# A feed-forward, attention, feed-forward block on one core: attention scores from three bf16 parts instead of two rounded fp32 parts, with four small pieces of work moved

## The chip, the cores and the metric

The kernel runs on one core of one Trainium2 chip. A core has a matrix engine (TensorE, PE in the profile; its weight loads stand apart as PEld), a vector engine (DVE), an activation engine (ACT), a general engine (POOL) and a queue that issues transfers (SP). Each works through its own list of instructions in order and waits on semaphores that the others raise. The metric is the time of the whole program on the device, in microseconds (us). Lower is better.

## The reference, cut to what matters

```python
# x: 8 batches x 256 tokens x 256 features, fp32
x = x + 0.5 * ffn(layernorm(x))          # hidden width 2048, 4-bit weights with scales
x = x + attention(layernorm(x))          # 16 heads of 16, causal, bias linear in position
x = x + 0.5 * ffn(layernorm(x))          # the same weights again

def ffn(y):                              # Wg, Wu, Wd unpacked from codes and scales
    return (gelu_tanh(y @ Wg.T) * (y @ Wu.T)) @ Wd.T

def attention(y):
    q, k, v = split_heads(y @ Wqkv.T + b_qkv)
    s = q @ k.T / 4 + bias               # masked above the diagonal
    return merge_heads(softmax(s) @ v) @ Wout.T + b_out
```

## The kernel before, in words

All arithmetic has to come out near fp32, and TensorE is fast on narrower operands. So each fp32 operand is kept as a rounded high part and a remainder ("low" part), and a product is three passes: high by high, high by low, low by high. The queries and keys are treated the same way, but their parts are stacked along the contraction: per head, 16 rows each for (high, high, low) of the queries against (high, low, high) of the keys, 2 rows for the position bias, and 2 rows for the negative row maximum. That makes 50 rows for the first scores and 52 for the second. Heads come in pairs. Head `a=0` of a pair lies on partitions 0 to 51 and head `a=1` on 64 to 115, so the two use different halves of the array.

The 2048 tokens are cut into 4 tiles of 512. A tile passes the feed-forward layer twice, which gives 8 passes `f` of 16 hidden blocks `n` (128 blocks `N` in all). The program is a list of steps `c` from -4 to 11. A step holds 8 hidden blocks in four stages `u`, each of two blocks `n0` and `n0+1`. In steps 0 to 7 the attention of batch `c` is threaded between the hidden blocks of other tiles. On PE a stage reads: `gate(n0)`, `scores`, `up(n0)`, a projection or transposition, `down(n0-1)`, `scores`, `gate(n0+1)`, `up(n0+1)`, two `values`, `scores_t`, `down(n0)`, another small piece, `scores_t`. The order on every engine is written out by hand; there is no planner.

The attention of a batch goes: `normalise_att` (DVE) writes `yn`; `transpose_att` (PE, stage 1); `qk_project` for queries (`t=0`, stage 3 two steps ahead) and keys (`t=1`, stage 0 one step ahead) into the PSUM bank `MISC`; `qk_high` (ACT) and `qk_low` (DVE) write the two parts to `HL`; `stack_rows` (SP) carries them into the stacks `QS` and `KS`. `scores` makes the scores once so that `maxima` (DVE) can find each row's maximum. `negative_max` (DVE) splits its negative, `transpose_max` (PE), `max_copy` (ACT) and `max_rows` (SP) put it into `QS`. `scores_t` makes the transposed scores with the maximum subtracted, `exps` and `p_high` (ACT) and `p_low` (DVE and POOL) make the two parts of the probabilities, and `values` multiplies by V. `context` (DVE) adds the three V parts, takes the reciprocal of the row sum, and writes `cx`; `transpose_ctx` and `out_project` follow in stage 2 of the next step. `stats`, `inv_std`, `normalise` and `transpose_y` do the layer norm of the next feed-forward pass in odd steps; `y_high` and `y_low` split its transposed result.

Three waits matter here. `context(c, 0)` stands in stage 1 on DVE and writes the `cx` that `transpose_ctx(c-1)`, in stage 2 on PE, must have read, so it waits with `dve.wait_ge(ct_ready, c)`; the hidden block's low part, `inter_low`, is queued behind it. `transpose_att` waits for `yn_a`. `gate` of a block waits for `gelu` of the block before (`pe.wait_ge(gelu_done, N)`), `up` for `inter`, and `down` for both halves `ih` (ACT, `inter_high`) and `il` (DVE, `inter_low`).

Of the kernel before, what the change touches and what calls it, by code (L numbers as in the profile page):

```python
# [21 lines left out]
P = 128  # L22
# [25 lines left out]
def macaron_kernel(nc, x, gate_pk, gate_sc, up_pk, up_sc, down_pk, down_sc, wqkv, bqk, bv, wout, bout, aux, out):  # L48
    ctx = ExitStack()
    with ctx:  # L50
# [42 lines left out]
        mx = sb("mx", [P, 2, 2, 2, HALF], F32)  # L93
        NM = sb("NM", [P, 2, 2, 2, 2, HALF], F32)
# [5 lines left out]
        HL = sb("HL", [P, 2, 2, S], F32R)  # L100
# [4 lines left out]
        auxr, _ = place("auxr", [P, S], F32R, e)  # L105
# [5 lines left out]
        MT = sb("MT", [16, S], F32R)  # L111
# [3 lines left out]
        QS, e = place("QS", [P, 2, PAIRS, S], F32R, region)  # L115
        KS, end = place("KS", [P, 2, PAIRS, S], F32R, e)
# [52 lines left out]
        qk_hi = sem("qk_hi")  # L169
        qk_lo = sem("qk_lo")  # L170
# [66 lines left out]
        def _(sp):  # L237
            xv = x.rearrange("b (s p) d -> p (b s) d", p=P)
            ov = out.rearrange("b (s p) d -> p (b s) d", p=P)
            for r, (w, c) in enumerate(ROUNDS):  # L240
# [11 lines left out]
                if r == 4:  # L252
                    sp.dma_start(wqs[:], wqkv).then_inc(wa_in, 16)
                    sp.dma_start(wos[:], wout).then_inc(wa_in, 16)
                    sp.dma_start(bqk_sb[:], bqk).then_inc(wa_in, 16)
                    sp.dma_start(bv_sb[:], bv.partition_broadcast(P)).then_inc(wa_in, 16)
                    sp.dma_start(bo_sb[:], bout.partition_broadcast(P)).then_inc(wa_in, 16)
                    sp.dma_start(auxs[:], aux.rearrange("r h s -> (r h) s")).then_inc(wa_in, 16)
# [4 lines left out]
            for a in range(2):  # L263
                for b in range(2):
                    sp.dma_start(KS[64 * a + 48:64 * a + 52, b].bitcast(F32),
                                 auxr[32 * a:32 * a + 32].bitcast(F32)).then_inc(aux_st, 16)
                    sp.dma_start(QS[64 * a + 48:64 * a + 50, b].bitcast(F32),
                                 auxr[64 + 16 * a:80 + 16 * a].bitcast(F32)).then_inc(aux_st, 16)

            def stack_rows(j, t):  # L270
                for part, done in ((0, qk_hi), (1, qk_lo)):
                    sp.wait_ge(done, 2 * (2 * j + t) + 2)
                    for g, which in enumerate(((0, 0, 1), (0, 1, 0))[t]):
                        for a in range(2):
                            if which == part:
                                row = 64 * a + HD * g
                                sp.dma_start((QS, KS)[t][row:row + HD, j % 2].bitcast(F32),
                                             HL[:, a, part, :].bitcast(F32)).then_inc(stk[t], 16)

            def max_rows(c, hf):  # L280
                sp.wait_ge(mt_copied, 2 * c + hf + 1)
                for a in range(2):
                    sp.dma_start(QS[64 * a + 50:64 * a + 52, c % 2, HALF * hf:HALF * hf + HALF, :].bitcast(F32),
                                 MT[8 * a:8 * a + 8, :].bitcast(F32)).then_inc(m_rows, 16)

# [101 lines left out]
        def _(act):  # L387
# [24 lines left out]
            def qk_high(j, t):  # L412
# [3 lines left out]
                for a in range(2):  # L416
                    act.wait_ge(qk_ready, 2 * q + 2)
                    act.activation(HL[:, a, 0, :], ps[:, MISC, S * a:S * a + S], ACT.Identity,
                                   bias=bqk_s[:, 2 * t + a:2 * t + a + 1]).then_inc(qk_hi, 1)

# [12 lines left out]
            def max_copy(c, hf):  # L433
                k = 2 * c + hf
                act.wait_ge(mt_ready, k + 1)
                if k > 0:
                    act.wait_ge(m_rows, 32 * k)
                act.activation(MT[:], ps[0:16, MISC, 0:S], ACT.Copy).then_inc(mt_copied, 1)

# [28 lines left out]
            for c in STEPS:  # L468
                f, odd = tile_of(c), c % 2
                for u in range(4):  # L470
# [36 lines left out]
                    if batch(c):  # L507
                        exps(c, 2 * u + 1)
                        p_high(c, 2 * u + 1)
                    if f == 0 and odd and u == 2:  # L510
# [4 lines left out]
                        act.activation(auxr[:], auxs[:], ACT.Copy).then_inc(wa_hi, 1)  # L515

        @block.vector
        def _(dve):
# [90 lines left out]
            def qk_low(j, t):  # L609
                q = 2 * j + t  # L610
                for a in range(2):
                    dve.wait_ge(qk_hi, 2 * q + 2)
                    dve.scalar_tensor_tensor(out=HL[:, a, 1, :], in0=ps[:, MISC, S * a:S * a + S],
                                             scalar=bqk_s[:, 2 * t + a:2 * t + a + 1], in1=HL[:, a, 0, :].bitcast(F32),
                                             op0=ALU.add, op1=ALU.subtract).then_inc(qk_lo, 1)
# [8 lines left out]
            def maxima(c, p):  # L624
                hf, pp = p // HALF, p % HALF
                dve.wait_ge(s_ready, 8 * c + p + 1)
                dve.tensor_reduce(mx[:, hf, 1, :, pp], ps[:, SCORE:SCORE + 2, 0:256], AX.X, ALU.max)  # L627
                dve.tensor_reduce(mx[:, hf, 0, :, pp], ps[:, SCORE:SCORE + 2, 256:384], AX.X, ALU.max).then_inc(mx_done, 1)

            def negative_max(c, hf):  # L630
                dve.wait_ge(mx_done, 8 * c + 4 * hf + 4)
                if c > 0:
                    dve.wait_ge(mt_ready, 2 * (c - 1) + hf + 1)
                dve.tensor_scalar(NM[:, hf, :, :, 0, :].bitcast(F32R), mx[:, hf], -1.0, None, ALU.mult).then_inc(nm_done, 1)
                dve.wait_ge(nm_done, 4 * c + 2 * hf + 1)
                dve.scalar_tensor_tensor(out=NM[:, hf, :, :, 1, :].bitcast(F32R), in0=mx[:, hf], scalar=-1.0,
                                         in1=NM[:, hf, :, :, 0, :], op0=ALU.mult, op1=ALU.subtract).then_inc(nm_done, 1)

# [7 lines left out]
            def context(c, qq):  # L646
                k = QUARTERS * c + qq
                dve.wait_ge(pv_done, 2 * k + 2)
                o = ps[:, VALUE, 0:8 * VP].rearrange("p (g v) -> p g v", v=VP)
# [422 lines left out]
```

## Time and profile before

| what | value |
| --- | --- |
| median of 3 runs | 767.25 us (766.0 to 767.82) |
| the profiled execution: its time | 767.6 us |
| its span, first to last instruction | 765.8 us |
| PE busy | 721.6 us, 94% of the span |
| DVE / ACT / POOL busy | 57% / 54% / 18% |
| share of the chain that ended last: PE / DVE / ACT / DMA | 83% / 11% / 2% / 1% |

A PE matmul's printed duration is from its start to its modelled end, and matmuls overlap in the pipeline. What a matmul costs is therefore read from the distance between starts. Rows that merge several instructions give the first one's start, the time from there to the last one's end, and their number (x6).

### The profile page before, as it was taken

What the parts mean: (1) busy time and instruction counts of PE and PEld (TensorE: products, weight loads), DVE (VectorE), ACT (ScalarE), POOL (GpSimd) and SP (SyncE); (2) the same over time, 40 slices, a digit from 0 to 9 for tenths busy, and PEclk for the clock granted to TensorE, in tenths of its full rate; (3) what the DMA queues carried; (4) which work ended last, traced back from release to release, by engine and by line L of the source; (5) the groups of instructions that cost most, each with busy time, mean ns of one, the idle gap of its engine ahead of it and who ended that gap; (6) DMA issues with size and microseconds to landing.
All of it is one profiled execution on the core that took longest, in us unless ns stands there. A gap on an engine that the chain in (4) does not pass through costs nothing.

```text
span 765.8 us, 13062 instructions
## 1 busy us (share of the span) xinstructions
PE 721.6 (94%) x5152; PEld 610.3 (80%) x5152; DVE 436.7 (57%) x861; ACT 415.0 (54%) x606; POOL 138.2 (18%) x126
## 2 busy tenths in 40 slices
PE   2898899999999999999899999999999999999997
PEld 1677788888788788788788788788788888888886
DVE  7788743565655666565666565666556453344333
ACT  2444433324777677677677677677676762223331
POOL 4434200110213213113213113212221110000000
PEclk9999999999999999999999999999999999999999
DMA  6421001402303203203203204103300000000000
GB/s 219 158 83 56 6 7 31 52 1 43 44 2 60 26 2 58 28 1 63 24 1 59 27 1 65 22 1 62 52 2 1 2 29 1 0 1 28 1 1 27
DMA packets 23011, 25.80 MB, mean 34 GB/s; under 512 B 2408, under 2 KB 19624, under 8 KB 22952
## 3 DMA queue, kind: packets, MB, share of 16 engines
q1 hardware_dynamic: 22952, 24.98, 16.7%
q8 instruction: 41, 0.67, 0.4%
q14 instruction: 18, 0.15, 0.1%
HBM read 9.83 MB, written 2.10 MB: 16 GB/s over the span
## 4 chain that ended last, share of the span: by engine, by line
PE 83%; DVE 11%; issue 2%; ACT 2%; DMA 1%; POOL 1%; DVEq 0%; SPq 0%
PE ps L759 43%; PE ps L795 7%; PE ps L798 7%; PE ps L797 7%; PE ps L901 3%; PE ps L896 3%; PE ps L921 3%; PE ps L862 2%; PE ps L857 2%; DVE dT L577 2%; DVE T L594 2%; PE ps L944 2%; DVE il L598 2%; PE ps L838 2%; DVE yn L563 1%
## 5 line engine op out<-in xcount | busy, mean ns | idle before, releaser
L759 PE MATMUL ps<-yT,WG 128*128 128x512 f32 x768 | 204.6, 402 | 3.2 <-issue 1.7
L759 PE MATMUL ps<-yT,WU 128*128 128x512 f32 x768 | 201.4, 398 | 0.5 <-DVE T L594 0.5
L795 PE MATMUL ps<-WD,ih 128*128 128x256 f32 x512 | 149.3, 292 | 17.8 <-DVE il L598 17.8
L759 PEld LDWEIGHTS ps<-yT,WU 128*128 128x128 f32 x768 | 142.0, 189 | 30.0 <-DVE T L594 1.0
L410 ACT ACTIVATE ih<-T 128x512 fp32r<-128x512 f32 x128 | 81.1, 633 | 151.8 <-DVE T L594 151.8
L759 PEld LDWEIGHTS ps<-yT,WG 128*128 128x128 f32 x768 | 136.0, 189 | 27.9 <-ACT T L406 2.2
L594 DVE TENSOR_TENSOR T<-ps,T 128x512 f32<-128x512 f32 x128 | 88.1, 688 | 119.9 <-PE ps L759 115.8
L406 ACT ACTIVATE T<-ps 128x512 f32<-128x512 f32 x128 | 76.6, 599 | 142.7 <-PE ps L759 142.3
L798 PE MATMUL ps<-WD,il 128*128 128x256 f32 x512 | 144.1, 281 | 0.0
L797 PE MATMUL ps<-WD,ih 128*128 128x256 f32 x512 | 143.8, 281 | 0.0
L598 DVE TENSOR_TENSOR il<-T,ih 128x512 fp32r<-128x512 f32 x128 | 91.8, 717 | 52.0 <-ACT ih L410 51.8
L795 PEld LDWEIGHTS ps<-WD,ih 128*128 128x128 f32 x512 | 96.3, 188 | 25.7 <-issue 22.1
L797 PEld LDWEIGHTS ps<-WD,ih 128*128 128x128 f32 x512 | 97.0, 190 | 2.7
L798 PEld LDWEIGHTS ps<-WD,il 128*128 128x128 f32 x512 | 96.0, 188 | 0.0
L359 POOL TENSOR_TENSOR Pl<-Pf,Ph 128x768 f16<-128x768 f32 x32 | 54.2, 1695 | 210.9 <-ACT Ph L455 210.9
L627 DVE TENSOR_REDUCE mx<-ps 128x2 f32<-128x512 f32 x64 | 44.1, 689 | 51.2 <-PE ps L862 50.5
L448 ACT ACTIVATE Pf<-ps,shift 128x768 f32<-128x768 f32 x64 | 57.6, 901 | 11.5 <-PE ps L901 11.1
L455 ACT ACTIVATE Ph<-Pf 128x768 f16<-128x768 f32 x64 | 54.1, 846 | 6.0 <-ACT Pf L448 0.4
L406 ACT ACT_TABLE_LOAD x33 | 42.3, 1283 | 0.6
L488 ACT ACT_TABLE_LOAD x32 | 41.1, 1283 | 0.6
L657 DVE TENSOR_TENSOR cx<-cs,rc 128x128 f32<-128x128 f32 x32 | 9.4, 293 | 41.0 <-PE ps L934 38.4
L644 DVE TENSOR_TENSOR Pl<-Pf,Ph 128x768 f16<-128x768 f32 x32 | 30.4, 949 | 1.8 <-ACT Ph L455 1.8
(96 smaller groups left out, 793.4 us busy)
## 6 DMA issues: line engine op xcount, KB each, us to landing
QS<-HL SPq DMA_DIRECT2D x48, 128.0 KB, 4.3
KS<-HL SPq DMA_DIRECT2D x48, 128.0 KB, 4.6
out<-X SPq DMA_DIRECT2D x8, 256.0 KB, 2.3
X<-in_x SPq DMA_DIRECT2D x1, 1536.0 KB, 9.8
pk<-in_gate_pk SPq DMA_DIRECT2D x4, 256.0 KB, 2.9
sc<-in_gate_sc SPq DMA_DIRECT2D x4, 256.0 KB, 2.9
pk<-in_up_pk SPq DMA_DIRECT2D x4, 256.0 KB, 2.9
sc<-in_up_sc SPq DMA_DIRECT2D x4, 256.0 KB, 3.3
```

Of the source, the lines that this page charges most:

```text
L359: pool.tensor_tensor(Pl[:, p % 2], Pf[:, p % 2], Ph[:, p % 2], ALU.subtract).then_inc(pl_pool, 1)
L406: act.activation(T[:, N % 2, :], ps[:, GATE, :], ACT.Gelu_apprx_tanh).then_inc(gelu_done, 1)
L410: act.activation(ih[:, N % 2, :], T[:, N % 2, :], ACT.Copy).then_inc(hi_done, 1)
L448: act.activation(Pf[:, p % 2], ps[:, SCORE:SCORE + 2, 0:384], ACT.Exp, bias=shift[:, 0:1]).then_inc(exp_done, 1)
L455: act.activation(Ph[:, p % 2], Pf[:, p % 2], ACT.Copy).then_inc(ph_done, 1)
L594: dve.tensor_tensor(T[:, N % 2, :], ps[:, UP, :], T[:, N % 2, :], ALU.mult).then_inc(inter_done, 1)
L598: dve.tensor_tensor(il[:, N % 2, :], T[:, N % 2, :], ih[:, N % 2, :].bitcast(F32), ALU.subtract).then_inc(lo_done, 1)
L627: dve.tensor_reduce(mx[:, hf, 1, :, pp], ps[:, SCORE:SCORE + 2, 0:256], AX.X, ALU.max)
L759: mm = pe.matmul(out, w[:, a, kt, col], b(kt), start=(kt == 0 and j == 0), stop=(kt == KT - 1 and j == 2))
L795: pe.matmul(o, ih[:, N % 2, tok], WD[:, n, 0, :], start=(n == 0 and s % 2 == 0), stop=False, skip_group_check=True)
L797: pe.matmul(o, ih[:, N % 2, tok], WD[:, n, 1, :], start=False, stop=False, skip_group_check=True)
L798: mm = pe.matmul(o, il[:, N % 2, tok], WD[:, n, 0, :], start=False, stop=(n == NT - 1), skip_group_check=True)
```

## The change

- Queries and keys are kept in three bf16 parts. The stacks hold (high, high, middle, high, low, middle) of the queries against (high, middle, high, low, high, middle) of the keys, 6 times 16 rows, 3 rows for the bias and 3 for the maximum: 99 rows for `scores`, 102 for `scores_t`, all bf16. Both heads of a pair lie on the same partitions, one after the other along the free dimension, so each matmul covers the full height of the array. The stacks take as many bytes as before.
- `qk_high` writes bf16; `qk_remainder` (DVE) leaves the remainder in PSUM, `qk_middle` (ACT, new) rounds it to bf16, `qk_low` (DVE) writes what is left.
- The negative maximum is split into three bf16 parts by four small DVE instructions instead of two. Its transposition is a bf16 matmul of 24 columns instead of an fp32 one of 16. One transfer instead of two carries it into `QS`; the number and size of the transfers of `HL` stay (6 for each of queries and keys of a batch).
- `context` is split into `context_sums` and `context_scaled`; for the first quarter of a batch the scaling moves from stage 1 to stage 2, behind `inter_low` of its first block.
- `normalise_att` moves from the middle of stage 1 to the end of stage 0; `stats` and `normalise` of the next pass move behind the second `inter_low` of stages 1 and 2.
- At the end of a pass, `y_high` of the first half goes ahead of `inter_high` on ACT, and `y_low` of the first half behind `inter_low` on DVE.

```diff
-        HL = sb("HL", [P, 2, 2, S], F32R)
+        HL = sb("HL", [P, 3, 2, S], BF16)
-        QS, e = place("QS", [P, 2, PAIRS, S], F32R, region)
-        KS, end = place("KS", [P, 2, PAIRS, S], F32R, e)
+        QS, e = place("QS", [P, 2, PAIRS, 2, S], BF16, region)
+        KS, end = place("KS", [P, 2, PAIRS, 2, S], BF16, e)
...
+            def qk_middle(j, t):
+                act.wait_ge(qk_rest, 2 * (2 * j + t) + 2)
+                act.activation(HL[:, 1].rearrange("p a s -> p (a s)"), ps[:, MISC, :], ACT.Copy).then_inc(qk_mid, 1)
...
                     if u == 3 and batch(c + 2):
                         qk_high(c + 2, 0)
+                        qk_middle(c + 2, 0)
...
-                    inter_high(N + 1)
                     if last:
                         y_high(f + 1, 0, GATE)
+                    inter_high(N + 1)
...
+                    if u == 0 and batch(c + 1):
+                        qk_middle(c + 1, 1)
...
-            def qk_low(j, t):
+            def qk_remainder(j, t):
...
+                    dve.scalar_tensor_tensor(out=part, in0=part, scalar=bqk_s[:, 2 * t + a:2 * t + a + 1],
+                                             in1=HL[:, 0, a, :], op0=ALU.add, op1=ALU.subtract).then_inc(qk_rest, 1)
+            def qk_low(j, t):
+                dve.wait_ge(qk_mid, 2 * j + t + 1)
+                dve.tensor_tensor(HL[:, 2].rearrange("p a s -> p (a s)"), ps[:, MISC, :],
+                                  HL[:, 1].rearrange("p a s -> p (a s)"), ALU.subtract).then_inc(qk_lo, 1)
...
                     k, q = value_pairs(c, u)
                     if batch(k):
-                        context(k, q // 2)
-                    inter_low(N + 1)
+                        context_sums(k, q // 2)
+                        if u != 1:
+                            context_scaled(k, q // 2)
+                    inter_low(N + 1)
+                    if last:
+                        y_low(f + 1, 0, GATE)
+                    if u == 0 and batch(c + 2):
+                        normalise_att(c + 2)
+                    if u == 1 and odd and f + 1 < 2 * TILES:
+                        stats(f + 1)
+                    if u == 2 and odd and f + 1 < 2 * TILES:
+                        normalise(f + 1)
...
                 for a in range(2):
-                    r = slice(64 * a, 64 * a + 50)
-                    pe.matmul(ps[:, SCORE + a, 0:256], QS[r, b, p, P:2 * P], KS[r, b, p, 0:2 * P], start=True, stop=False,
+                    r = slice(0, 6 * HD + 3)
+                    pe.matmul(ps[:, SCORE + a, 0:256], QS[r, b, p, a, P:2 * P], KS[r, b, p, a, 0:2 * P], start=True,
...
                 for qt in range(2):
-                    mm = pe.transpose(ps[0:16, MISC, P * qt:P * qt + P],
-                                      NM[:, hf, qt].rearrange("p a l h -> p (a l h)"), ident[:, :])
+                    mm = pe.matmul(ps[0:24, MISC, P * qt:P * qt + P], NM[:, hf, qt].rearrange("p l h a -> p (l h a)"),
+                                   identb[:, :], start=(qt == 0), stop=True, skip_group_check=True)
```

The order of DVE at the seam of stages 0 and 1 of step 3 (`il` is `inter_low`, `HL` and `ps` the parts of the keys, `mx` the maxima, `Pl` is `p_low`, `T` is `inter`, `yn` the normalised input). Before:

```order
L598 TENSOR_TENSOR il<-T,ih 128x512
L613 SCALAR_TENSOR_TENSOR HL<-ps,bqk_s,HL 128x256 x2
L627 TENSOR_REDUCE mx<-ps 128x2
L628 TENSOR_REDUCE mx<-ps 128x2
L644 TENSOR_TENSOR Pl<-Pf,Ph 128x768
L594 TENSOR_TENSOR T<-ps,T 128x512
L598 TENSOR_TENSOR il<-T,ih 128x512
L563 TENSOR_SCALAR yn<-X,mva,rstda 128x256 x2
```

And in the changed kernel:

```order
L600 TENSOR_TENSOR il<-T,ih 128x512
L565 TENSOR_SCALAR yn<-X,mva,rstda 128x256 x2
L616 SCALAR_TENSOR_TENSOR ps<-ps,bqk_s,HL 128x256 x2
L634 TENSOR_REDUCE mx<-ps 128x2
L635 TENSOR_REDUCE mx<-ps 128x2
L621 TENSOR_TENSOR HL<-ps,HL 128x512
L656 TENSOR_TENSOR Pl<-Pf,Ph 128x768
L596 TENSOR_TENSOR T<-ps,T 128x512
```

The two `yn` instructions moved up by a stage, and one 512-column instruction (`HL`) stands new ahead of `Pl` and `T`.

DVE from the second hidden block of stage 1 into stage 2 of the same step (`cs` and `rc` are the sums and reciprocals of the context, `cx` its scaled value, `CT` the low part of the transposed context of the batch before, `st` and `mv` the tile statistics). Before:

```order
L657 TENSOR_TENSOR cx<-cs,rc 128x2x64
L598 TENSOR_TENSOR il<-T,ih 128x512
L627 TENSOR_REDUCE mx<-ps 128x2
L628 TENSOR_REDUCE mx<-ps 128x2
L644 TENSOR_TENSOR Pl<-Pf,Ph 128x768
L594 TENSOR_TENSOR T<-ps,T 128x512
L598 TENSOR_TENSOR il<-T,ih 128x512
L664 TENSOR_TENSOR CT<-ps,CT 128x512
```

And in the changed kernel:

```order
L666 RECIPROCAL rc<-ps 128x8
L600 TENSOR_TENSOR il<-T,ih 128x512
L530 BN_STATS st_65<-X 128x6 x4
L533 BN_AGGR mv<-st_65 128x2 x4
L634 TENSOR_REDUCE mx<-ps 128x2
L635 TENSOR_REDUCE mx<-ps 128x2
L656 TENSOR_TENSOR Pl<-Pf,Ph 128x768
L596 TENSOR_TENSOR T<-ps,T 128x512
L600 TENSOR_TENSOR il<-T,ih 128x512
L674 TENSOR_TENSOR cx<-cs,rc 128x2x64
L681 TENSOR_TENSOR CT<-ps,CT 128x512
```

`cx` moved from ahead of the first `il` to behind the second, and the statistics came in behind the first.

ACT in stage 3 of the same step (`T` is `gelu`, `ih` is `inter_high`, `HL` the parts of the queries). Before:

```order
L406 ACTIVATE T<-ps 128x512
L410 ACTIVATE ih<-T 128x512
L418 ACTIVATE HL<-ps,bqk_s 128x256 x2
L406 ACTIVATE T<-ps 128x512
L488 ACT_TABLE_LOAD
```

And in the changed kernel:

```order
L401 ACTIVATE T<-ps 128x512
L405 ACTIVATE ih<-T 128x512
L413 ACTIVATE HL<-ps,bqk_s 128x256 x2
L418 ACTIVATE HL<-ps 128x512
L401 ACTIVATE T<-ps 128x512
```

The middle part stands between the high part and the next `gelu`.

## Rows read from the trace of the kernel before

**Rows 1.** Busy time of the engines in step 4, with PE's granted clock

```profile
core 0: us, PE busy (x) PEld busy (x) DVE busy (x) ACT busy (x) POOL busy (x), PEclk, DMA share, GB/s
404.68:459.89 55.21, 53.41 (x435) 44.00 (x433) 33.72 (x68) 37.44 (x53) 9.95 (x9) 1.00 0.22 30
```

**Rows 2.** Waits of PE over the span: total us, times, longest

```profile
PE ps L795 <- DVE il L598: 17.8, 17, 1.4
...
PE ps L808 <- DVE yn L563: 5.5, 7, 1.1
```

**Rows 3.** Timeline of PE, stage 0 of step 3: gate, first scores, v_project

```profile
345.19 1.64 PE L759 MATMUL ps<-yT,WG 128*128 128x512 f32 x6
346.76 0.39 PE L857 MATMUL ps<-KS,QS 50*128 50x256 f32 x2
346.98 0.22 PE L859 MATMUL ps<-KS,QS 50*128 50x128 f32 x2
347.14 0.39 PE L862 MATMUL ps<-mask,identb 128*128 128x256 bf16 x2
...
348.75 1.60 PE L838 MATMUL ps<-WQ,yTa 128*128 128x256 f32 x12
```

**Rows 4.** Timeline of PE, 47 ns from 347.43: the second mask matmul's start

```profile
347.26 0.27 PE L862 MATMUL ps<-mask,identb 128*128 128x256 bf16 x1
```

**Rows 5.** Timeline of PE without attention, end of the pass in step 9

```profile
685.77 1.55 PE L759 MATMUL ps<-yT,WG 128*128 128x512 f32 x6
687.16 1.54 PE L759 MATMUL ps<-yT,WU 128*128 128x512 f32 x6
...
692.04 0.36 PE L795 MATMUL ps<-WD,ih 128*128 128x256 f32 x1 [0.95 <-DVE il L598]
```

**Rows 6.** Timeline of PE, up and values in step 3: first and last of 24

```profile
353.71 1.52 PE L759 MATMUL ps<-yT,WU 128*128 128x512 f32 x6
355.07 0.20 PE L921 MATMUL ps<-Vx,Ph 128*128 128x49 bf16 x1
...
355.66 0.18 PE L921 MATMUL ps<-Vx,Pl 128*128 128x49 bf16 x1
```

**Rows 7.** Weight loads by line and form: the bf16 mask (busy us, mean ns)

```profile
L862 PEld LDWEIGHTS ps<-mask,identb 128*128 128x128 bf16 x128 | 7.3, 97 | 5.0
```

**Rows 8.** Timeline of PE in step 3: stage 1, and the start of stage 2

```profile
365.48 1.62 PE L759 MATMUL ps<-yT,WG 128*128 128x512 f32 x6
368.16 0.72 PE L808 MATMUL ps<-ident,yn 128*128 128x128 f32 x4 [1.06 <-DVE yn L563]
...
372.87 0.38 PE L881 MATMUL ps<-ident,NM 128*16 128x128 f32 x2
...
378.93 0.36 PE L795 MATMUL ps<-WD,ih 128*128 128x256 f32 x1 [1.08 <-DVE il L598]
```

**Rows 9.** Timeline of DVE in the same stretch

```profile
360.38 0.88 DVE L613 SCALAR_TENSOR_TENSOR HL<-ps,bqk_s,HL 128x256 fp32r<-128x256 f32 x2 [2.82 <-ACT HL L418]
...
363.18 0.95 DVE L644 TENSOR_TENSOR Pl<-Pf,Ph 128x768 f16<-128x768 f32 x1
...
366.44 1.58 DVE L563 TENSOR_SCALAR yn<-X,mva,rstda 128x256 f32<-128x256 f32 x2
...
377.89 0.29 DVE L657 TENSOR_TENSOR cx<-cs,rc 128x128 f32<-128x128 f32 x1 [5.18 <-PE ps L934]
```

**Rows 10.** Timeline of ACT in step 3: the gelu of stages 1 and 3

```profile
363.38 0.60 ACT L406 ACTIVATE T<-ps 128x512 f32<-128x512 f32 x1
...
397.43 0.60 ACT L406 ACTIVATE T<-ps 128x512 f32<-128x512 f32 x1 [2.45 <-PE ps L759]
```

**Rows 11.** Timeline of DVE at the end of the pass in step 9

```profile
691.21 0.68 DVE L598 TENSOR_TENSOR il<-T,ih 128x512 fp32r<-128x512 f32 x1
```

**Rows 12.** Timeline of PE in step -3, while weights are unpacked

```profile
80.88 0.36 PE L795 MATMUL ps<-WD,ih 128*128 128x256 f32 x1 [1.41 <-DVE il L598]
```

**Rows 13.** Page, transfers by issue: number, KB each, median us to landing

```profile
KS<-HL SPq DMA_DIRECT2D x48, 128.0 KB, 4.6
```

More of the change, by code:

```diff
@@ L104, in macaron_kernel @@
         auxs, e = place("auxs", [P, S], F32, cursor[0] - 2 * 2 * 384 * 4)
-        auxr, _ = place("auxr", [P, S], F32R, e)
+        auxr, _ = place("auxr", [P, S], BF16, e)
         Ph = sb("Ph", [P, 2, 2, 384], F16)
@@ L262, in _ @@
             sp.wait_ge(wa_hi, 4)
[L263 to L268, printed above, removed]
-            def stack_rows(j, t):
[L271 to L278, printed above, removed]
+            for b in range(2):
+                sp.dma_start(KS[6 * HD:6 * HD + 6, b], auxr[0:6 * H]).then_inc(aux_st, 16)
+                sp.dma_start(QS[6 * HD:6 * HD + 3, b], auxr[3 * H:6 * H]).then_inc(aux_st, 16)
+            def stack_rows(j, t):
+                for part, done, n in ((0, qk_hi, 2), (1, qk_mid, 1), (2, qk_lo, 1)):
+                    sp.wait_ge(done, n * (2 * j + t + 1))
+                    for g, which in enumerate(((0, 0, 1, 0, 2, 1), (0, 1, 0, 2, 0, 1))[t]):
+                        if which == part:
+                            sp.dma_start((QS, KS)[t][HD * g:HD * g + HD, j % 2], HL[:, part]).then_inc(stk[t], 16)
             def max_rows(c, hf):
                 sp.wait_ge(mt_copied, 2 * c + hf + 1)
-                for a in range(2):
-                    sp.dma_start(QS[64 * a + 50:64 * a + 52, c % 2, HALF * hf:HALF * hf + HALF, :].bitcast(F32),
-                                 MT[8 * a:8 * a + 8, :].bitcast(F32)).then_inc(m_rows, 16)
+                sp.dma_start(QS[6 * HD + 3:6 * HD + 6, c % 2, HALF * hf:HALF * hf + HALF], MT[:]).then_inc(m_rows, 16)
             def store(f):
@@ L436, in max_copy @@
                 if k > 0:
-                    act.wait_ge(m_rows, 32 * k)
-                act.activation(MT[:], ps[0:16, MISC, 0:S], ACT.Copy).then_inc(mt_copied, 1)
+                    act.wait_ge(m_rows, 16 * k)
+                act.activation(MT[:], ps[0:24, MISC, 0:S], ACT.Copy).then_inc(mt_copied, 1)
             def exps(c, p):
@@ L644, in p_low, with context_sums @@
                 dve.tensor_tensor(Pl[:, p % 2], Pf[:, p % 2], Ph[:, p % 2], ALU.subtract).then_inc(pl_dve, 1)
-            def context(c, qq):
+            def context_sums(c, qq):
                 k = QUARTERS * c + qq
                 dve.wait_ge(pv_done, 2 * k + 2)
+                if k > 0:
+                    dve.wait_ge(cx_done, k)
                 o = ps[:, VALUE, 0:8 * VP].rearrange("p (g v) -> p g v", v=VP)
@@ L692, in _ @@
                         maxima(j, p)
+                    if u == 1 and batch(c + 1):
+                        qk_low(c + 1, 1)
                     k, q = (c - 1, 7) if u == 0 else (c, 2 * u - 1)
@@ L704, in _ @@
                     if u == 3 and batch(c + 2):
-                        qk_low(c + 2, 0)
-                    if u == 1 and batch(c + 2):
-                        normalise_att(c + 2)
+                        qk_remainder(c + 2, 0)
+                    if u == 2 and batch(c):
+                        context_scaled(c, 0)
                     if u == 2 and batch(c - 1):
@@ L715, in _ @@
                         negative_max(c + 1, 0)
-                    if u == 1 and odd and f + 1 < 2 * TILES:
-                        stats(f + 1)
-                    if u == 2 and odd and f + 1 < 2 * TILES:
-                        normalise(f + 1)
+                    if u == 3 and batch(c + 2):
+                        qk_low(c + 2, 0)
                     inter(N + 1)
@@ L1013, in _stack_constants @@
     bias = (pos[None, :] * slopes[:, None]).astype(np.float32)
-    hi = _bits12(bias)
-    lo = bias - hi
-    rows = np.ones((16, PAIRS, S), np.float32)
-    for a in range(2):
-        rows[4 * a] = hi[a::2]
-        rows[4 * a + 1] = lo[a::2]
+    rows = np.ones((6, H, S), np.float32)
+    for part in range(3):
+        rows[part] = _bits8(bias)
+        bias = bias - rows[part]
     return rows
```

72 lines of the change are left out of this document (40 added, 32 removed).

## The prediction

> **What bounds the kernel.** I read the busy times by stretch first, then PE's waits, then the timeline of one odd step. In step 4, PE is busy for 53.41 of 55.21 us at a granted clock of 1.00, the higher of its two levels, 2.4 GHz, while DVE has 33.72 and ACT 37.44 [rows 1]. So a step of attention ends when PE has got through its list. Two things can shorten it: matmuls that follow each other closer, and waits of PE that vanish. Over the span PE waits 17.8 us for `inter_low` (17 times) and 5.5 us for the normalised attention input (7 times) [rows 2]. Seven of the 17 are of one kind, 1.08 us each, in stage 2 of steps 1 to 7 [rows 8].
>
> **The scores.** A block of scores is what stands between `gate` and `up`. Between the start of `gate` and that of `v_project` lie 3.56 us [rows 3]. `gate` alone takes 1.39 [rows 5], and `up` the same. At its start `gate` still shares the array with the second mask matmul of the block ahead: that one starts at 347.26, takes 0.12 if it goes as the first did (347.14 to 347.26), and the next matmul is printed 0.03 later [rows 3, 4]; so 0.09 goes off. The block costs 3.56 - 2 x 1.39 - 0.09 = 0.69 us; I use 0.70. What fills it: the two heads of a pair do start together (x2 on one row), but the next pair starts 0.22 later and the masks 0.16 after that. And the first pair starts at 346.76, 0.10 after `gate`'s end at 345.28 + 1.39 = 346.67.
>
> Afterwards the same columns go through at full height in bf16, one head after the other: twice 256 and 128 columns, then the masks. No such 99-row matmul is in the trace. Nearest: the bf16 mask, 256 columns, 0.12 from start to start [rows 3, 4], and the `values`, 49 columns, 0.59 / 23 = 0.026 [rows 6]. On a straight line between these, 128 columns take 0.06. The block is 2 x (0.12 + 0.06) + 0.12 + 0.11 = 0.59. For the entry from fp32: `values` follows `up` after 1.36, no gap at all [rows 6], so I add 0.01. That is 0.60, and 0.10 saved in each of 128 blocks: **12.8 us**. Bounds: if 128 columns cost as much as 256 and the entry gap of 0.10 stays, the block is 0.81 and loses 14 us; if a 256-column matmul takes 0.11 and a 128-column one half of that, it is 0.55 and gains 19. I stay near the line, since both ends of it are bf16 at full height, with weight loads of 97 ns that overlap [rows 7].
>
> The Trainium skill, in "TensorE: Matmul & The Clock Gate" (Part 3, row and column tiling), says the opposite of what I take: matmuls on different row groups run at the same time, a start some 4 ns apart, so giving that up doubles a pair. By that rule a pair would last one matmul, and the change would add 0.12 + 0.06 to each block, 23 us in all; the sum below would come to 771 instead of 735. The trace shows the starts together, but not the time of one: 0.22 and 0.16 instead of 0.12 and 0.06.
>
> **The maxima's transposition.** Its two fp32 matmuls print 0.38 us with their drain [rows 8]. Two bf16 matmuls of 128 columns by the line above take 0.12. The saving is between 0 and 0.26 each, 16 times; I take 0.1: **1.6 us**.
>
> **The wait for yn.** `gate` at 365.48 ends 0.09 + 1.39 later, at 366.96, but the transposition starts at 368.16: `normalise_att` (1.58) ended at 368.02 [rows 8, 9]. So the loss is 1.20 where the row says 1.06; the printed gap is short by 0.14. Moved to the end of stage 0, `normalise_att` lies in an idle time of 2.82 of DVE [rows 9], and nothing is late. What the transposition also waits for is the keys' low part, which now comes later: behind `maxima` in stage 1. It moves from 361.26 (360.38 + 0.88) behind the maxima of stage 1, to where `p_low` starts now, at 363.18, and with 0.68 like `il` [rows 9, 11] it ends at 363.9; PE comes at 367. All seven waits go: 5.5 + 7 x 0.14 = **6.5 us**.
>
> **The wait for cx.** DVE stands 5.18 us until the transposed context is read, then writes `cx`, then `inter_low`; PE waits 1.08 [rows 8, 9]. With `cx` behind `inter_low` of stage 2, the low part of stage 1 can start where the idle time starts, at 372.7, five microseconds sooner. `cx` (0.29) then lies in a stretch where DVE has already nothing in front of PE. In odd steps the statistics (under 2 us) take a part of the 5.18. Saved: 7 x (1.08 + 0.14) = **8.5 us**.
>
> **Ends of passes and start.** At the end of the pass in step 9, PE waits 0.95 for `il`, which starts at 691.21 behind a `y_low` on DVE [rows 5, 11]. That `y_low` is a 512-column instruction like `il` (0.68) and now comes after it; on ACT `inter_high` and `y_high` change places, and both are over at the same time as before. So `il` starts where `y_low` started, about 0.7 sooner. Three such ends (steps -3, -1, 9): **2.1 us**. While weights are unpacked, the statistics no longer stand ahead of the unpacking that PE's 1.41 waits for [rows 12]; between 0 and 1.4, I take **1.1**, as the same work then delays the next block.
>
> **What is added.** `qk_low` and two small splits on DVE: 16 x (0.68 + 2 x 0.3, the latter by `cx`) = 20 us over 8 steps, in each of which it idles for over 20 [rows 1, 9, 11]. `qk_middle` on ACT: 16 x 0.60, by the 512-column `gelu` [rows 10]. Two places queue something behind it. In stage 1 the table load and `gelu` follow `qk_middle`, and `gate` of the second block waits for that `gelu`: it ends at 363.98 now [rows 10], 364.6 then, against 365.48 less two cheaper blocks, 365.3: 0.7 of cover. In stage 3 `gelu` starts at 397.43 after 2.45 idle; in it DVE's remainder (0.88) and `qk_middle` (0.6) go, and 0.7 is left after PE's gain. So both cost nothing; without cover each would cost up to 0.6 in 8 stages, 5 us. The last transfer of the keys starts 2.7 later, at about 364, and lands 4.6 later [rows 13], before 369; the scores that need it come in stage 2, after the row at 372.87 [rows 8]. The queue has the same six transfers of each, and one less for each half of the maxima.
>
> **Sum.** 12.8 + 1.6 + 6.5 + 8.5 + 2.1 + 1.1 = 32.6, from the profiled execution's 767.6 (span 765.8 and 1.8 around it, which stay): 735.0 us. That execution is 0.35 above the median of the runs, within their spread; I say 735.0.
>
> **Rivals.**
> (1) The score blocks gain nothing: a weight load of 99 rows or a 128-column matmul takes 0.11 to 0.12, and the block stays at 0.70. For it: a weight load is printed as 97 ns [rows 7], longer than a 128-column matmul. Against: `values` go at 0.026 with equal loads. Time: 735.0 + 12.8 = 748.
> (2) New waits take the place of the old: with PE ahead by 3 to 4 us a step, ACT's or DVE's queue (the two covers of 0.7) ends last, and half of the 15 us of removed waits returns. For it: ACT's order is one chain of `exps`, table load and `gelu` in each stage. Time: 742.
> (3) Slower: two heads really ran side by side, and what makes the block 0.70 is something else that stays. Then full height adds 0.18 to each block, 23 us, against the other 19.8: 771. It decides from a block of 0.70 + 19.8 / 128 = 0.85 on. Against: the pairs' measured 0.22 and 0.16 [rows 3]. The Trainium skill's rule of Part 3, named above, is this rival.
> (4) PE's waits were only symptoms, and another engine takes the same time to end each step, so nothing changes: 767. Against: DVE and ACT have 17 and more idle microseconds in a step [rows 1].
>
> **Chances.** Forecast 0.70, (1) 0.12, (2) 0.12, (3) 0.04, (4) 0.02. The range goes from 726 (the block's better bound, 6 us, and the transposition's, 2.5) to 750, over (1) and (2). About 0.2%, 1.5 us, is what a measurement of this kernel can tell from no change: faster 0.94, same 0.02, slower 0.04.
>
> **What would show it.** Right: `scores` blocks of about 0.60 with starts 0.12, 0.06, 0.12, 0.06 apart; no wait for `yn` in stage 1 and none at the first `down` of stage 2; step 4 in about 51 us instead of 55.2 (16 x 0.10, 2 x 0.1, and 1.2 for each of two waits); a clock still at 1.00. Wrong: starts 0.1 or more apart for 128 columns; a new wait of PE for `gelu`, or for the stacked rows in stage 2; any stretch at the clock's lower level.

## The result, and the profile after

The changed kernel takes 731.62 us (median of 4 runs, 730.82 to 732.42), the kernel before, run beside it, 767.17 (766.0 to 767.82). The ratio is 0.9538, with an interval of 0.9522 to 0.9555: 35.5 us, or 4.6%, are gone. The forecast was 735.0, in a range of 726 to 750. The profiled execution lasted 732.42 us, with a span of 730.6 (before 765.8).

The page's busy times by engine:

```profile
PE 702.2 (96%) x5152; PEld 609.8 (83%) x5152; DVE 457.8 (63%) x909; ACT 421.5 (58%) x622; POOL 136.2 (19%) x126
```

Step 4 by itself, with the columns of [rows 1], and PE's waits over the span (total us, times, longest):

```profile
385.27:436.13 50.86, 50.86 (x435) 43.84 (x433) 34.96 (x74) 38.16 (x55) 9.81 (x9) 1.00 0.24 32
```

```profile
PE ps L778 <- DVE yn L543: 13.5, 1, 13.5
PE ps L820 <- DVE il L600: 6.4, 6, 1.2
PE ps L784 <- ACT T L401: 2.3, 1, 2.3
```

Step 4 lasts 50.86 us instead of 55.21, and PE is busy in all of it, with the same 435 matmuls and weight loads as in [rows 1]. DVE and ACT do more than before (34.96 and 38.16 us), in a shorter step, and still do not end last. Of the waits in [rows 2], the seven for `yn` in the steps and the seven for `il` behind `cx` have no row any more. What is left, apart from the first wait of 13.5 us (13.0 before), lies in the first passes, while weights are unpacked.

The scores in stage 0 of step 3, on PE's timeline of the changed kernel (start, us with drain, engine and line, operation, tiles, shape, count):

```profile
330.33 1.64 PE L784 MATMUL ps<-yT,WG 128*128 128x512 f32 x6
331.81 0.28 PE L882 MATMUL ps<-KS,QS 99*128 99x256 bf16 x1
331.93 0.22 PE L884 MATMUL ps<-KS,QS 99*128 99x128 bf16 x1
331.99 0.27 PE L882 MATMUL ps<-KS,QS 99*128 99x256 bf16 x1
332.10 0.22 PE L884 MATMUL ps<-KS,QS 99*128 99x128 bf16 x1
332.15 0.38 PE L887 MATMUL ps<-mask,identb 128*128 128x256 bf16 x2
332.29 1.64 PE L784 MATMUL ps<-yT,WU 128*128 128x512 f32 x6
333.77 1.58 PE L863 MATMUL ps<-WQ,yTa 128*128 128x256 f32 x12
```

The starts are 0.12, 0.06, 0.11, 0.05 and 0.14 apart, and the first one stands 331.81 - 330.33 = 1.48 behind `gate`'s, 1.39 of its own and the 0.09 that it shares with the masks ahead of it: no gap on the entry is left. By the prediction's own sum the block costs 333.77 - 330.33 - 2 x 1.39 - 0.09 = 0.57 us, where it was 0.69.

There are four blocks in a stage, and not all stand between the same neighbours. Stage 0 of step 4 from its first `gate` to that of stage 1, before and after:

```profile
404.68 1.55 PE L759 MATMUL ps<-yT,WG 128*128 128x512 f32 x6
...
417.85 1.64 PE L759 MATMUL ps<-yT,WG 128*128 128x512 f32 x6
```

```profile
385.27 1.55 PE L784 MATMUL ps<-yT,WG 128*128 128x512 f32 x6
...
397.88 1.64 PE L784 MATMUL ps<-yT,WG 128*128 128x512 f32 x6
```

13.17 us became 12.61. No wait of PE is printed in either stretch, so the difference is that of the four blocks: 0.56, or 0.14 each.

### The profile page after: what moved, and what is told of

Its sections match the earlier page's. It is cut to its first block, busy times and chain, and to the rows that moved or that the text cites. A ratio compares the mean times of both kernels' runs of the same rounds, so it can differ in the third digit from the quotient of the medians.

```text
span 730.6 us, 13137 instructions
## 1 busy us (share of the span) xinstructions
PE 702.2 (96%) x5152; PEld 609.8 (83%) x5152; DVE 457.8 (63%) x909; ACT 421.5 (58%) x622; POOL 136.2 (19%) x126
## 4 chain that ended last, share of the span: by engine, by line
PE 92%; DVE 5%; DMA 1%; issue 1%; ACT 1%; SPq 0%; DVEq 0%
PE ps L784 50%; PE ps L820 8%; PE ps L822 8%; PE ps L823 8%; PE ps L946 3%; PE ps L921 2%; PE ps L882 2%; DVE dT L579 2%; PE ps L926 2%; PE ps L887 2%; PE ps L969 2%; PE ps L863 2%; DVE wf L589 1%; PE ps L778 1%; PE ps L884 1%; PE ps L923 1%
## 5 line engine op out<-in xcount | busy, mean ns | idle before, releaser
L656 DVE TENSOR_TENSOR Pl<-Pf,Ph 128x768 f16<-128x768 f32 x32 | 33.6, 1050 | 2.6 <-ACT Ph L454 2.6
L882 PE MATMUL ps<-KS,QS 99*128 99x256 bf16 x128 | 28.7, 278 | 0.0
## 6 DMA issues: line engine op xcount, KB each, us to landing
X<-in_x SPq DMA_DIRECT2D x1, 1536.0 KB, 10.4
```

## Experiments

Each ratio is to the kernel before, run beside it.

**1. The scores' format alone.** The new scores, with every moved piece put back:

```diff
-                    if u == 2 and batch(c):
-                        context_scaled(c, 0)
+                    if u == 1 and batch(c + 2):
+                        normalise_att(c + 2)
...
+                    if u == 2 and odd and f + 1 < 2 * TILES:
+                        normalise(f + 1)
                     inter(N + 1)
```

> The changed scores alone: all moved pieces (context scaling, input normalisation, tile statistics, order of the first halves at the end of a pass) go back to where they were. Theory A, the two parts of the change add up: 128 blocks x 0.135 us less, the maxima's transposition 16 x 0.09 more, so about 767.2 - 15.9 = 751; the waits for yn and cx stay at about 1.2 each. Rival B, PE that runs ahead only waits longer at the places that were not moved: the 14 waits grow by 0.3 to 0.5 each, and the time is 755 to 758.

Measured: 760.17, ratio 0.9903 (0.9887 to 0.992), so 7.4 us gained. PE's waits in it:

```profile
PE ps L817 <- DVE il L600: 16.6, 17, 1.4
PE ps L830 <- DVE yn L565: 10.6, 7, 1.6
PE ps L918 <- ACT Pf L447: 2.0, 4, 0.6
```

The shorter blocks bring PE earlier to work that is not ready: the wait for `yn` grows from 5.5 to 10.6 us and a new one of 2.0, for the exponentials, stands at `scores_t`. These two take back 7.1 us as printed. So PE's lead turns into waits, and more of it than the rival theory gave. The printed waits for `il` lose 1.2, but from start to start nothing is gained at the seven behind `cx`: 1.68 us from the transposition of `cx` to `down`, as before. Counted so, the blocks' 17.9 (below) lose 1.0 to small waits inside them, `yn` takes back 5.2, the exponentials 2.3, the maxima's transposition 1.3 (below), and the start 0.8 (a later first input, and a fall of the granted clock). That leaves 7.3, against 7.4 measured.

**2. The moves alone.** The kernel before, with fp32 scores, and the pieces in their new places:

```diff
-                    if u == 1 and batch(c + 2):
-                        normalise_att(c + 2)
+                    if u == 2 and batch(c):
+                        context_scaled(c, 0)
```

> The kernel before with the moved pieces alone, scores as before. Theory A, they add up: 14 waits of 1.2 to 1.3 us, three ends of passes at 0.8 and about 1 us of the start go, 19.5 in all, so about 747.7. Rival B, the moves help only because PE runs faster or the queues are shorter: less than half of it, 757 or more.

Measured: 747.37, ratio 0.9743 (0.9728 to 0.9757): 20.2 us, close to the prediction's four terms for the moves (6.5 + 8.5 + 2.1 + 1.1 = 18.2; with the waits for `yn` and `cx` counted from start to start, 6.7 and 9.3, it is 19.2). The only wait of PE for `il` is

```profile
PE ps L804 <- DVE il L598: 7.3, 7, 1.2
```

and none for `yn` in the steps.

**3. bf16 at half height.** The kernel before with the stacked parts, and so the scores' operands, in bf16 (its parts are rounded to bf16), still 50 rows and two heads side by side:

```diff
-        HL = sb("HL", [P, 2, 2, S], F32R)
+        HL = sb("HL", [P, 2, 2, S], BF16)
...
-        QS, e = place("QS", [P, 2, PAIRS, S], F32R, region)
+        QS, e = place("QS", [P, 2, PAIRS, S], BF16, region)
```

> The kernel before with its stacks of scores in bf16 instead of rounded fp32, still two parts, 50 and 52 rows, two heads on the two halves of the array; the low parts are thereby rounded to bf16. Theory F, the height makes the block cheap: the entry gap of 0.09 to 0.10 us and the pairs' 0.22 and 0.16 stay, the block stays at about 0.70, and the time at 765 to 768. Theory B, the type makes it cheap, through the shorter weight loads: the block falls to 0.57 or less, and the time to 750 or less.

Measured: 756.78, ratio 0.9865 (0.985 to 0.9879), 10.4 us, which neither theory gave. PE's timeline:

```profile
341.13 1.65 PE L760 MATMUL ps<-yT,WG 128*128 128x512 f32 x6
342.71 0.29 PE L858 MATMUL ps<-KS,QS 50*128 50x256 bf16 x2
342.83 0.22 PE L860 MATMUL ps<-KS,QS 50*128 50x128 bf16 x2
342.98 0.39 PE L863 MATMUL ps<-mask,identb 128*128 128x256 bf16 x2
344.60 1.12 PE L839 MATMUL ps<-WQ,yTa 128*128 128x256 f32 x8
```

In bf16 the pair of 256 columns is over after 0.12 us, the time of one matmul. That is the rule of the Trainium skill, "TensorE: Matmul & The Clock Gate" (Part 3), under which matmuls on different row groups run at once: for bf16 this row agrees. In rounded fp32 0.22 passed until the next pair [rows 3], and the weight loads show on what. The loads of the two pairs on PEld's timeline, in the kernel before and then here:

```profile
346.75 0.19 PEld L857 LDWEIGHTS ps<-KS,QS 50*128 50x128 f32 x2 [0.36 <-ACT Pf L448]
346.86 0.19 PEld L859 LDWEIGHTS ps<-KS,QS 50*128 50x128 f32 x2
```

```profile
342.70 0.10 PEld L858 LDWEIGHTS ps<-KS,QS 50*128 50x128 bf16 x2 [0.36 <-ACT Pf L449]
342.72 0.10 PEld L860 LDWEIGHTS ps<-KS,QS 50*128 50x128 bf16 x2
```

In rounded fp32 the second pair's loads start 0.11 behind the first pair's, and its matmuls 0.12 behind these loads (346.98). In bf16 the loads start 0.02 behind. The pairs of 128 columns take 0.16 and 0.15 to the masks, so the type makes no difference there. This fits two heads side by side in both types, with the 0.10 that rounded fp32 adds lying in late weight loads.

What takes the gain away is the change of height: 342.71 - 341.13 - 1.48 = 0.10 on the way in, and 0.15 instead of 0.06 on the way out to the masks. Both are the same to 0.01 in rounded fp32 [rows 3], so they go with the height and not with the type. The block is 344.60 - 341.13 - 2.78 - 0.09 = 0.60, against 0.57 at full height with one head after the other. Over the 128 blocks, from start to start, the type alone gains 12.0 us, of which longer waits for `yn` take back 1.7.

**4. fp32 at full height.** The kernel before, where `scores_t` multiplies all 116 rows in rounded fp32 (this leaves the reference's scores):

```diff
                 for a in range(2):
-                    r = slice(64 * a, 64 * a + 52)
+                    r = slice(0, 116)
```

> The kernel before with the second scores alone at full height in rounded fp32: each of their matmuls takes rows 0 to 115, so both heads' rows and 12 filler rows enter each score, which leaves the reference's scores. 64 of the 128 blocks change. Theory F, the height makes the block cheap: no entry gap, starts 0.12 and about 0.06 apart, the 64 blocks fall by 0.10 to 0.13, so 759 to 761. Theory B, the type: fp32 weight loads of 0.18 us keep the block at 0.70 or above, and the time at 767 or more.

Measured: 767.3, ratio 0.9998 (0.9989 to 1.0008), no change. PE's timeline of one block:

```profile
344.22 0.36 PE L901 MATMUL ps<-QS,KS 116*128 116x256 f32 x1
344.42 0.22 PE L903 MATMUL ps<-QS,KS 116*128 116x128 f32 x1
344.48 0.34 PE L901 MATMUL ps<-QS,KS 116*128 116x256 f32 x1
344.66 0.23 PE L903 MATMUL ps<-QS,KS 116*128 116x128 f32 x1
```

The weight loads of the first two of these, on PEld's timeline:

```profile
344.20 0.19 PEld L901 LDWEIGHTS ps<-QS,KS 116*128 116x128 f32 x1
344.31 0.19 PEld L903 LDWEIGHTS ps<-QS,KS 116*128 116x128 f32 x1
```

One head after the other goes with starts 0.20, 0.06, 0.18 and 0.06 apart, 0.50 in all, where bf16 in the changed kernel needs 0.34 (331.81 to 332.15). The four loads start 0.11 to 0.12 apart whatever the matmuls' columns, and each is printed with 0.19 instead of the 0.10 of a bf16 one ([rows 7]: 97 ns). Equal height takes the gap on the entry away, the loads of the two short matmuls give it back, and the sum is zero. So the height gains nothing by itself. The type alone gains 12.0 us in the blocks (experiment 3), and the height adds the rest of the changed kernel's 17.9 once the operands are bf16.

**5. The maxima's transposition with 128 columns of weights.** In the changed kernel the transposition goes slower, not faster. Its rows, and those of a `down`, before the experiment:

```profile
329.43 0.28 PE L823 MATMUL ps<-WD,il 128*128 128x256 f32 x1
329.63 0.28 PE L906 MATMUL ps<-identb,NM 128*24 128x128 bf16 x2
329.85 0.28 PE L921 MATMUL ps<-QS,KS 102*128 102x256 bf16 x1
...
709.89 0.28 PE L820 MATMUL ps<-WD,ih 128*128 128x256 f32 x1
...
711.32 1.55 PE L784 MATMUL ps<-yT,WG 128*128 128x512 f32 x6
```

From the start of the last `down` matmul to the scores 0.42 us pass, though that matmul needs 0.12 and two bf16 matmuls of 128 columns 0.11 to 0.12. The weights there are 24 columns wide. The experiment gives the maxima a tile of 128, zeros behind the 24:

```diff
-        NM = sb("NM", [P, 2, 2, 3, HALF, 2], BF16)
+        NMw = sb("NM", [P, 2, 2, P], BF16)
+        NM = NMw[:, :, :, 0:6 * HALF].rearrange("p f t (l h a) -> p f t l h a", l=3, a=2)
...
-                    mm = pe.matmul(ps[0:24, MISC, P * qt:P * qt + P], NM[:, hf, qt].rearrange("p l h a -> p (l h a)"),
+                    mm = pe.matmul(ps[:, MISC, P * qt:P * qt + P], NMw[:, hf, qt, :],
```

> The changed kernel, with the maxima's transposition loaded as 128 columns of weights (24 filled, the rest zero) instead of 24. In the changed kernel's trace the first of its two matmuls starts 0.207 us after the down matmul ahead of it, where 0.119 is usual, and what follows the second starts 0.151 later. Theory: a weight load of fewer columns than 128 is not hidden behind the matmul ahead, as with the loads of 50 rows. Then both gaps go, 16 x 0.17 = 2.8 us, and the time is about 728.9. Rival: the gaps belong to the change of type or to the wait for the maxima; then nothing changes, 731.6.

Measured: 724.27 (723.79 to 724.64), ratio 0.9438 (0.9425 to 0.9451). It is the fastest of all kernels here, 7.4 us faster than the changed one. The same places:

```profile
325.93 0.27 PE L826 MATMUL ps<-WD,il 128*128 128x256 f32 x1
326.05 0.28 PE L909 MATMUL ps<-identb,NM 128*128 128x128 bf16 x2
326.17 0.27 PE L924 MATMUL ps<-QS,KS 102*128 102x256 bf16 x1
...
702.07 0.28 PE L823 MATMUL ps<-WD,ih 128*128 128x256 f32 x1
...
703.46 1.55 PE L787 MATMUL ps<-yT,WG 128*128 128x512 f32 x6
```

The stretch from `down` to scores is now 0.24 instead of 0.42, which is 16 x 0.18 = 2.9 us. The rest was not expected: each `down` of 12 matmuls goes in 703.46 - 702.07 = 1.39 us instead of 711.32 - 709.89 = 1.43. Over several hundred microseconds the means are 1.398 and 1.430, so 128 x 0.032 = 4.1 us. Nothing was edited in `down`; but the tiles behind `NM` lie elsewhere in memory, and `ih` and `il` are those of them that `down` reads. Experiments 9 to 12 follow this up.

**6. The middle part twice.** ACT writes the queries' middle part once more, into a spare slot, so that ACT has 0.6 us more ahead of `gelu` in stages 1 and 3:

```diff
                 act.wait_ge(qk_rest, 2 * (2 * j + t) + 2)
+                act.activation(HL[:, 2].rearrange("p a s -> p (a s)"), ps[:, MISC, :], ACT.Copy)
                 act.activation(HL[:, 1].rearrange("p a s -> p (a s)"), ps[:, MISC, :], ACT.Copy).then_inc(qk_mid, 1)
```

> The changed kernel with a second ACT instruction of the size of qk_middle ahead of each of them (it writes the low part's place, which qk_low then overwrites). Theory: the 0.7 us of cover in stages 1 and 3 is there, so 0.59 more hides and the time is 731.6 to 732.5. Rival: the cover is used up already: up to 0.6 in each of 14 stages, 735 to 740.

Measured: 732.18, ratio 0.9546 (0.9533 to 0.9559): the same as without it. Even twice the added work lies beside PE's.

**7. `cx` back in its old place** (the rest as changed):

```diff
-                    if u == 2 and batch(c):
-                        context_scaled(c, 0)
...
-                        if u != 1:
-                            context_scaled(k, q // 2)
+                        context_scaled(k, q // 2)
```

> The changed kernel with the scaling of the first context quarter back in stage 1. Theory: seven waits at the first down of stage 2 return at 1.2 to 1.3 us each, so 740.0 to 740.8. Rival: with PE ahead the wait is shorter or hidden, under 736.

Measured: 746.12, ratio 0.9724 (0.9711 to 0.9737), 14.5 us more than the changed kernel, and a time above the 740 to 741 that was expected. PE and DVE around the wait in step 3:

```profile
364.59 0.36 PE L817 MATMUL ps<-WD,ih 128*128 128x256 f32 x1 [1.08 <-DVE il L600]
...
367.00 0.28 PE L879 MATMUL ps<-KS,QS 99*128 99x256 bf16 x1 [0.74 <-DVE mx L635]
```

```profile
363.54 0.29 DVE L674 TENSOR_TENSOR cx<-cs,rc 128x128 f32<-128x128 f32 x1 [5.22 <-PE ps L956]
...
364.36 1.40 DVE L530 BATCH_NORM_STATS2 st<-X 128x6 f32<-128x256 f32 x4
365.95 0.66 DVE L634 TENSOR_REDUCE mx<-ps 128x2 f32<-128x512 f32 x1
```

The 1.08 us come back at `down`, and DVE stands 5.22 us ahead of `cx` again. The statistics are now queued behind that wait, so the maxima come 1.4 us later than without them, and the next scores wait 0.74 for these in odd steps (2.2 us in all). From start to start the waits behind `cx` cost 9.3 and those for the maxima 2.7; another 1.7 stands ahead of `scores_t`. That is 13.7, against 13.3 between the two profiled spans. The move of the statistics therefore depends on that of `cx`.

**8. `yn` back in its old place** (the rest as changed):

```diff
+                    if u == 1 and batch(c + 2):
+                        normalise_att(c + 2)
...
-                    if u == 0 and batch(c + 2):
-                        normalise_att(c + 2)
```

> The changed kernel with normalise_att back in the middle of stage 1. Theory: the seven waits of transpose_att return at their old size, 0.96 us each, so 738.3. Rival: they return longer, since the keys' low part and qk_middle now lie ahead of the normalisation in stage 1: 1.5 to 2 us each, 742 to 745.

Measured: 744.29, ratio 0.97 (0.9687 to 0.9714): 12.7 us more. PE's waits have

```profile
PE ps L833 <- DVE yn L565: 10.6, 7, 1.6
```

and DVE's timeline, in step 3, shows what it stands behind:

```profile
354.59 0.68 DVE L621 TENSOR_TENSOR HL<-ps,HL 128x512 bf16<-128x512 f32 x1
...
358.25 1.58 DVE L565 TENSOR_SCALAR yn<-X,mva,rstda 128x256 f32<-128x256 f32 x2
```

The new `qk_low` (0.68) stands ahead of it in this stage, and PE comes sooner, so the wait is 1.6 at most instead of 1.1.

**9. A gap of 832 bytes** in a partition, behind `NM` in the changed kernel, which moves `ih` and `il` to where experiment 5 has them, and leaves the 24 columns:

```diff
         NM = sb("NM", [P, 2, 2, 3, HALF, 2], BF16)
+        sb("gap", [P, 832 // 4], F32)
```

> The changed kernel with 832 unused bytes per partition ahead of ih and il, so that everything behind lies where it lay in the run with 128 columns, and the maxima's transposition stays at 24 columns. That run's down products went at 1.398 us each instead of 1.430 in every other run, without attention beside them. Theory P, the place of ih and il in a partition sets it: 128 x 0.032 = 4.1 us less than the changed kernel, about 727.5, with down at 1.398. Rival W, the wider transposition or chance did it: 731.6, with down at 1.430.

Measured: 726.87, ratio 0.9467 (0.9454 to 0.948). `down` takes 1.398 on the mean, which is worth 4.1 of the 4.8 us that an unused gap gains here.

**10. The 128 columns without the shift.** The wide tile lies behind all others, and a gap of the old size stands in its place:

```diff
-        NM = sb("NM", [P, 2, 2, 3, HALF, 2], BF16)
+        sb("gap", [P, 2, 2, 3, HALF, 2], BF16)
...
+        NMw = sb("NM", [P, 2, 2, P], BF16)
```

> The transposition of the maxima with 128 columns of weights again, but its tile laid behind all others, so that ih and il stay where they are in the changed kernel. Theory P: down stays at 1.430 and only the gaps around the transposition go, 16 x 0.17 to 0.18 = 2.8 us, so about 728.8. Rival W: down falls to 1.398 here too, 724.3.

Measured: 728.46, ratio 0.9489 (0.9476 to 0.9502), with `down` at 1.430: 3.2 us gained, by the transposition's 2.9. So experiment 5 is these two gains side by side, 4.8 + 3.2 = 8.0 against 7.4 measured.

**11. A gap of 64 bytes** in place of 832:

```diff
+        sb("gap", [P, 64 // 4], F32)
```

> The changed kernel with 64 unused bytes per partition ahead of ih and il. If what counts of the place is its remainder by 128 (32 before, 96 with 832 bytes and with 64), down goes at 1.398 and the time is about 727.5. If it is how far ih lies from a multiple of a larger power of two, or something else that 64 bytes hardly move, down stays at 1.430 and the time at 731.6.

Measured: 727.41, ratio 0.9474 (0.9461 to 0.9487), `down` at 1.398. With 64 and with 832 bytes `ih` begins at the same remainder by 128, namely 96, and the time is the same; before and after the change it is 32. The two gaps differ by 768 bytes, so they agree by 256 as well, and nothing here tells the two apart.

**12. The wide tile with remainder 0** (experiment 5 and 32 bytes more):

```diff
+        sb("gap", [P, 8], F32)
```

> The run with 128 columns for the maxima, with 32 more unused bytes ahead of ih and il, so that their place has remainder 0 by 128 instead of 96. If remainder 32 is the one bad place, down stays at 1.398 and the time at 724.3. If the 32 bytes over a multiple of 64 still cost something (the weights yT, whose place is a multiple of 128, are not comparable, since their matmuls have 512 columns), down falls further, and each 0.01 is 1.3 us.

Measured: 727.18, ratio 0.9477 (0.9463 to 0.9492), with `down` at 1.433. An even multiple of 128 is no better than 32; 96 is the best of the three that were tried. The kernels before and after both have 32, so this adds nothing to the difference that the change makes.

## Why the prediction was right, and which steps were not

**The sum.** Forecast 32.6 us, measured 35.2 in the spans. Put together from the rows of after, and with losses counted from start to start: blocks 128 x 0.14 = 17.9, `yn` 6.7, `cx` 7 x 1.33 = 9.3, ends of passes 2.4, start -0.1, transposition -1.3: 34.9. The total is nearer than its terms, and that is luck: the blocks gave 5.1 more than forecast, the transposition 2.9 and the start 1.2 less.

**The score blocks: the block after read rightly, the one before not, and the size too small.** The term of 12.8 is 17.9. The step that was mis-sized is "0.60, and 0.10 saved in each of 128 blocks". The order of starts is as forecast to 0.01, but no entry gap is left where 0.01 was added, and the straight line's 0.06 for 128 columns is 0.05 to 0.06: 0.12 or 0.13 between `gate` and `up`. And the one place in [rows 3] stood for all four blocks of a stage, where those behind `v_project` and `values` gain 0.16 (408.16 to 410.22 before, 388.62 to 390.52 after). Experiments 3 and 4 add why. The old block lost on the changes of height (0.10 in, 0.09 out) and on the late loads of rounded fp32 (0.10). The prediction took the pairs' "0.22 and 0.16 instead of 0.12 and 0.06" as its evidence against two heads side by side; experiment 3 shows them side by side in bf16, with the same 0.10 and 0.15 around them. So the first half of rival (3) fits the runs. Its second half, that what makes the block 0.70 stays, was wrong: the changes of height and the loads both went. The sum doesn't rest on the misreading, as 0.70 was measured and the price after came from full-height rows; the 0.04 given to that rival does.

**The maxima's transposition: wrong sign.** "Two bf16 matmuls of 128 columns by the line above take 0.12" and 0.1 saved each time forecast a gain of 1.6. Before, from the start of `down`'s last matmul to the first score row 0.43 us passed, but of these 0.09 to 0.10 were the entry gap of the score block, already counted there; after, it is 0.42, with no such gap. So the step costs 0.08 more, 16 times, 1.3 us. The forecast had the price of 128-column matmuls from rows with 128 columns of weights [rows 4] and took it for 24 of them. Experiment 10 shows that the width is the cause: with 128, 0.24.

**The waits for `yn` and `cx`: right.** In the changed kernel, PE's timeline in step 3 at the two places of [rows 8]:

```profile
349.82 1.64 PE L784 MATMUL ps<-yT,WG 128*128 128x512 f32 x6
351.30 0.63 PE L833 MATMUL ps<-ident,yn 128*128 128x128 f32 x4
...
359.98 0.60 PE L959 MATMUL ps<-ident,cx 128*128 128x128 f32 x4
360.33 0.37 PE L820 MATMUL ps<-WD,ih 128*128 128x256 f32 x1
```

The transposition follows `gate` after 1.48 instead of 2.68: the 1.20 that the prediction read behind a printed 1.06. `down` follows that of `cx` after 0.35, without a wait; before it was 1.68, a loss of 1.33 behind a printed 1.08, where the prediction added 0.14. Experiments 2, 7 and 8 show that the moves do it.

**The parts are not a sum.** The prediction's price of each move was that of the kernel before. By the ratios, the moves are worth 20 us on the old scores (experiment 2), and 28 on the new ones (0.9903 to 0.9538). The new scores are worth 7 alone and 16 behind the moves. The second rival, in which PE's lead is eaten by what is queued on DVE and ACT, is what happens when the format comes without the moves; with them, the covers hold.

**The two covers of 0.7: right.** ACT in step 3, stage 3 of the changed kernel, with the idle time ahead in brackets:

```profile
378.15 0.60 ACT L401 ACTIVATE T<-ps 128x512 f32<-128x512 f32 x1 [0.67 <-PE ps L784]
```

ACT still stands 0.67 us ahead of `gelu` (2.45 in [rows 10]), as worked out; and in experiment 6 another 0.6 ahead of it costs nothing.

**Ends of passes: right. The start: the size was wrong.** The other waits for `il` fell from 17.8 - 7 x 1.08 = 10.2 us to 6.4, where 3.2 was forecast for both terms. The three ends gave 2.4 from start to start, where 2.1 was forecast. At the start, the step that failed is "I take 1.1": the wait of [rows 12] falls from 1.41 to 1.20 only, and also in experiment 2, where the clock stays at 1.00, it is 1.21. Another 0.69 goes at 91 us, where `up` waited for `T`. Against these stand 0.50, as the first input reaches PE at 13.53 instead of 13.03 (12.2 to 13.7 over the profiles of the experiments), and 0.41 at a fall of the granted clock. One stretch of it, columns as in [rows 1], with PE's clock as the third number from the end:

```profile
26.00:27.00 1.00, 1.00 (x4) 0.75 (x3) 1.00 (x3) 0.00 (x0) 0.00 (x0) 0.50 1.01 357
```

Between 24 and 28 us the clock lay below 1.00, down to 0.50, the lower level of 1.2 GHz, behind an idle time of PE of 2.33 us (1.50 before, with the clock at 1.00). One `gate` is printed with 2.93 us instead of 1.65. Most of that is not lost: a wait of 1.02 for `il` that the kernel before has behind it is gone here. In experiment 10, without the fall, the `gate` that starts at 35.48 here starts at 34.29, but 0.77 of these 1.19 stood there at the first `gate` already (17.23 and 16.46). The forecast had named "any stretch at the clock's lower level" among what would show it wrong; it came, and cost about 0.4 us of this execution. The clock also fell within 2 us of this place in the profiles of experiments 1, 3, 4, 6 and 7.

## What to carry to other kernels

A tiled (half-height) matmul block between full-height ones is to be priced with its two changes of height, and in bf16: here 0.60 us tiled, 0.57 at full height, 0.69 tiled in rounded fp32. When the bounding engine gets faster, each thing that is queued late on another engine is to be repriced at the new pace, because moves that were worth 20 us were worth 28 afterwards. A matmul's price is taken from rows with the same width of weights, and an edit that shifts the tiles behind it is timed against an unused gap of the same size, since a shift alone was worth 4 to 5 us.

## What the runs showed of the hardware

- A pair of heads on two row groups takes the time of one matmul in bf16 (0.12 us, 256 columns). In rounded fp32 the next pair starts 0.22 later, 0.12 behind its weight loads, which start 0.11 behind those of the pair ahead; pairs of 128 columns take 0.15 to 0.16 to the masks in either type. That the fp32 pairs run side by side too is the likely reading, not tested by itself.
- A change between half and full height costs 0.10 on the way in and about 0.09 on the way out, in bf16 and in rounded fp32. Why is open.
- A weight tile of 24 columns between tiles of 128 costs 0.18 us for the two matmuls that use it (0.42 against 0.24).
- Weight loads in rounded fp32 start 0.11 to 0.12 us apart even where a matmul of 128 columns needs half of that; those in bf16 follow their matmuls at 0.06.
- `down`'s pace changes when the tiles that hold its weights, `ih` and `il`, are shifted in the partition: 1.430 us for 12 matmuls with a remainder of 32 by 128 bytes, 1.433 with 0, 1.398 with 96. Why is open; only these three remainders were run, and other tiles are shifted with them.
